# A decoder layer on one core: stacked rows filled to 128, chunk lists for the maxima, paired products, scattered results and a first batch with its own plan

**Profile.** The page is one execution under the profiler, slowest core; times in us unless marked ns, Lnnn a source line. Parts: engine busy times, 40 slices in busy tenths (PEclk is TensorE's granted clock), DMA queues, the critical chain, the costliest instruction groups (busy, mean ns, idle before and its releaser), DMA issues.

```text
span 1382.2 us, 23604 instructions
## 1 busy us (share of the span) xinstructions
PE 1058.7 (77%) x8674; PEld 542.3 (39%) x8674; DVE 734.5 (53%) x1864; ACT 705.1 (51%) x1371; POOL 400.8 (29%) x583
## 2 busy tenths in 40 slices
PE   1374458689949895999498985899489999998670
PEld 1132224334524452445344452445234444433460
DVE  2021247366727673767365763667276778881223
ACT  0231223467637673757365663676367667776110
POOL 0242413052305231523142240523052221110225
PEclk7656658799979897989796896999798899998795
DMA  5371444144414441344225421643144211110232
GB/s 161 110 232 46 143 156 146 55 150 151 121 51 148 158 122 66 110 158 147 77 83 163 124 93 46 183 149 104 57 154 150 79 49 49 62 36 2 74 98 58
DMA packets 124529, 149.24 MB, mean 108 GB/s; under 512 B 10767, under 2 KB 113011, under 8 KB 120959
## 3 DMA queue, kind: packets, MB, share of 16 engines
q1 hardware_dynamic: 121599, 144.23, 32.7%
q0 software_dynamic: 2816, 3.51, 0.9%
HBM read 92.50 MB, written 55.16 MB: 107 GB/s over the span
## 4 chain that ended last, share of the span: by engine, by line
PE 43%; DMA 27%; SPq 11%; POOL 10%; issue 4%; DVE 3%; ACT 3%; POOLq 0%; DVEq 0%; ACTq 0%
PE bank L984 37%; DMA sk<-d_sk 9%; DMA d_rel<-qe 5%; PE bank L1040 5%; DMA d_sk<-qkp 4%; DMA qs<-d_m 4%; SPq L421 3%; DMA d_m<-mp 2%; SPq L443 2%; SPq L447 2%; POOL ktmp L369 2%; DMA bias_raw<-d_rel 2%; POOL kp L373 2%; POOL kp L371 1%; POOL kp L367 1%
## 5 line engine op out<-in xcount | busy, mean ns | idle before, releaser
L820 DVE TENSOR_REDUCE mx<-bank 128x1 f32<-128x512 f32 x768 | 512.9, 688 | 333.2 <-PE bank L984 329.4
L684 ACT ACTIVATE pr<-bank 128x512 f32<-128x512 f32 x832 | 484.5, 598 | 249.3 <-PE bank L984 237.1
L984 PE MATMUL bank<-qs,ks_raw 75*128 75x256 bf16 x1664 | 331.2, 284 | 20.9 <-DMA qs<-d_m 20.9
L984 PE MATMUL bank<-ks_raw,qs 72*128 72x512 bf16 (+1 forms) x1024 | 333.2, 357 | 15.5 <-DVE mx L820 15.4
L984 PE MATMUL bank<-pr,vb 128*9 128x256 f32 x3328 | 272.8, 401 | 0.5 <-ACT pr L684 0.4
L603 POOL TENSOR_TENSOR zp<-zp,smx 128x512 f32<-128x512 f32 x128 | 133.1, 1040 | 389.8 <-DVE smx L858 389.5
L984 PEld LDWEIGHTS bank<-qs,ks_raw 75*128 75x128 bf16 x1664 | 163.0, 101 | 136.9 <-issue 21.2
L984 PEld LDWEIGHTS bank<-ks_raw,qs 72*128 72x128 bf16 x1024 | 91.3, 100 | 233.7 <-DVE mx L820 123.4
L984 PE MATMUL bank<-estack,sq 72*128 72x256 bf16 x256 | 56.7, 308 | 162.8 <-DMA sk<-d_sk 155.8
L858 DVE CUSTOM_DVE_ANT_0 zp<-bank,bias_raw 128x256 f32<-128x256 f32 x256 | 97.7, 419 | 148.0 <-PE bank L984 104.4
L721 ACT COPY qe<-bank 128x512 f32<-128x512 f32 x128 | 75.5, 591 | 193.1 <-PE bank L984 156.8
(11 more groups left out here) (170 smaller groups left out, 883.9 us busy)
## 6 DMA issues: line engine op xcount, KB each, us to landing
d_rel<-qe SPq DMA_DIRECT2D x128, 256.0 KB, 4.3
bias_raw<-d_rel SPq DMA_DIRECT2D x64, 512.0 KB, 5.0
ks_raw<-d_k SPq DMA_DIRECT2D x32, 902.2 KB
d_k<-kp SPq DMA_DIRECT2D x24, 401.0 KB, 5.5
ctxs<-in_ctx_dram SPq DMA_DIRECT2D x8, 768.0 KB, 13.2
sq<-d_sq SPq DMA_DIRECT2D x24, 192.0 KB
sk<-d_sk SPq DMA_DIRECT2D x8, 576.0 KB
qs<-d_q SPq DMA_DIRECT2D x96, 48.0 KB
```

The lines of the kernel that those rows point to most:

```text
L684: nc.scalar.activation(pr[:, n % NPR, :], b_sc[n % 3][:, :], ACT.Exp, scale=SCALE).then_inc(s_ex, 1)
L820: nc.vector.tensor_reduce(mx4[:, h, st, c % NFC:c % NFC + 1], bank[:, 0:CH], AX, ALU.max).then_inc(s_mr, 1)
L984: return nc.tensor.matmul(dst, lhsT, rhs, start=start, stop=stop, skip_group_check=shared)
```

**Starting point.**

| | us |
|---|---|
| median of three runs | 1382.08 (1378.27 to 1388.65) |
| profiled execution | 1383.98 |
| its span | 1382.2 |
| first and last cross scores (matmuls of `qs` with `ks_raw` by 256 columns) | 230.5, 1266.4 |
| busy: TensorE, VectorE, ScalarE, GpSimd | 1058.7, 734.5, 705.1, 400.8 |
| mean granted clock of TensorE | 0.84 |
| moved by DMA | 149.24 MB |

**Reference program.**

```python
x = _layernorm(x + self_attention(x))            # 8 x 256 x 128, 16 heads of 8
x = _layernorm(x + cross_attention(x, ctx))      # keys and values from ctx, 8 x 1601 x 128
x = _layernorm(x + experts(x))                   # 8 experts, at most 320 tokens each

# self attention: relative positions are added twice
att_rel_pos = jnp.einsum('bhsd,pd->bhsp', q, pos_emb_k)
att_pos = jnp.take_along_axis(att_rel_pos, att_idxs, axis=3)
att = softmax((q @ k.T + att_pos + att_pos) / sqrt(8));  y = (att @ v) @ Wp.T
# cross attention: softmax over 1601 keys
out = (softmax(q @ k.T / sqrt(8)) @ v) @ Wo.T
# experts: argmax of softmax(t @ Wr), first come first served up to the capacity
eout = relu(ein @ W1) @ W2
comb = where(kept, eout[flat], t);  out = comb * where(kept, pmax, 1)
```

**Change tried.** The stacks of query, key and position rows keep 72 rows of parts (75 with the maxima) but stand in tiles of 128 partitions whose other rows are zero or unused by the other operand, and matmuls take all 128 rows. The scratch layout is ordered by head dimension first, and the stacks of self attention are loaded by groups of four heads, each with its own semaphore, instead of a whole batch at once. The rows of the maxima go from GpSimd's tile straight to the stack. Side jobs use up to seven banks while the attention leaves them free. Chunks are given to the steps by lists, up to three in a step, and products are made for two tiles at a time. The first batch has a plan of its own, 69 steps long. Experts' results carry the token's number and go straight from each expert to the output.

```diff
+    LEAD = 22
+    AHEAD = 106
+    WHEN = {
+        "ctxT": (11.5, 13, 22, 24),
+        "kp": (13.5, 14.5, 23.5, 26),
+        "vp": (55.5, 56.5, 57, 58.75),
+        "qe": (13.5, 15.5, 17.5, 19.5, 22.5, 24, 26, 28.5, 29.5, 35, 35.5, 37.5, 40.5, 42.5, 44.5, 46.5),
+        "sc": (30, 32, 34, 36, 39, 40, 43, 45.5, 48.5, 49.75, 52, 54, 57.75, 59.25, 61.25, 63.75),
...
+        "mT": (-9, 4, 17, 30),
+    }
+    def ahead(b):
+        k0 = SLOTS * b - AHEAD
+        if b > 1:
+            at(k0 - 28, "xload", b)
+            at(k0 - 26, "cload", b)
+            at(k0 - 14, "sqstore", b)
+            for g in range(NQ):
+                at(k0 - 10 + 9 * g, "sqload", b, g)
...
+    FIRST = {
+        "xT": (0,),
+        "qk": (0.25,),
...
+        "sqload": (2, 7.5),
...
     for b in range(B):
-        k0 = SLOTS * b - AHEAD
+        if b == 0:
+            ahead_of_all(-69)
+        else:
+            ahead(b)
-        at(k0 + 5, "sqstore", b)
-        at(k0 + 6, "sqload", b)
...
+        ring = (6, 7, 0, 1, 2, 3, 4) if j < -LEAD else (6, 7, 0, 1, 2) if j < -2 else (6, 7)
...
-        d_sk = nc.dram_tensor("d_sk", (B, NP, HD, H, S), bf16).ap()
+        d_sk = nc.dram_tensor("d_sk", (B, HD, NP, H, S), bf16).ap()
-        sk = sb("sk", [KR, H, S], bf16)
+        sk = sb("sk", [P, H, S], bf16)
...
+            def load_by_first(b, rows, scratch, heads, done):
+                sp.dma_start(rows[0:KR, heads].rearrange("r h s -> r (h s)"),
+                             scratch[b, :, :, heads].rearrange("d a h s -> (d a) (h s)").unsqueeze(1)
+                             .to_broadcast([HD * NP, NP, (heads.stop - heads.start) * rows.shape[2]])
+                             ).then_inc(done, 16)
+            def load_by_second(b, rows, scratch, heads, done):
                 for c in range(NP):
+                    sp.dma_start(rows[c:KR:NP, heads].rearrange("r h s -> r (h s)"),
+                                 scratch[b, :, c, heads].rearrange("d h s -> d (h s)").unsqueeze(1)
+                                 .to_broadcast([HD, NP, (heads.stop - heads.start) * rows.shape[2]])
+                                 ).then_inc(done, 16)
-                        wait_full(sp, "sc", b - 1, H - 1)
-                        wait_full(sp, "qe", b - 1, H - 1)
-                    load_by_first(b, sq[:], d_sq, s_sst)
-                    load_by_second(b, sk[:], d_sk, s_sst)
+                        wait_full(sp, "sc", b - 1, arg * QH + QH - 1)
+                        wait_full(sp, "qe", b - 1, arg * QH + QH - 1)
+                    load_by_first(b, sq, d_sq, heads, s_sst[arg])
+                    sp.wait_ge(s_skd, 16 * NP * (b + 1))
+                    load_by_second(b, sk, d_sk, heads, s_kst[arg])
...
                 if name == "mload":
-                    sp.wait_ge(s_md, 16 * (NQ * b + arg + 1))
-                    wait_past(sp, s_pv, TT * (NQ * (b - 1) + arg + 1))
-                    sp.dma_start(qs[KR:KM, arg * QH:(arg + 1) * QH, :].rearrange("r h s -> r (h s)"),
-                                 d_m[b, :, arg * QH:(arg + 1) * QH].rearrange("c h t s -> c (h t s)")
-                                 ).then_inc(s_ml[arg], 16)
+                    for c in range(NP):
+                        sp.wait_ge(s_mp, 4 * (NQ * b + arg) + (1, 3, 4)[c])
+                        sp.dma_start(qs[KR + c:KR + c + 1, arg * QH:(arg + 1) * QH, :]
+                                     .rearrange("r h (t s) -> r (h t) s", t=ST), mp[:, c, :]).then_inc(s_ml[arg], 16)
...
             for j in range(J0, J1):
-                a, c = units(j)
+                a, c, d = units(j)
...
-                attend(j)
+                unit(d)
+                t = j % TT
+                if t % 2:
+                    attend(j - 1)
+                if t % 2 or t == TT - 1:
+                    attend(j)
...
+            def scatter(e, tiles):
+                pool.wait_ge(s_res, e + 1)
+                for r in tiles:
+                    n = min(P, CAP - r * P)
+                    nc.gpsimd.indirect_dma_start(
+                        out=out.rearrange("b s d -> (b s) d"), out_offset=bass.IndirectOffsetOnAxis(
+                            ap=ein[0:n, e, r, D + 1:D + 2].bitcast(i32), axis=0),
+                        in_=res[0:n, e % NRES, r, :], in_offset=None, bounds_check=B * S - 1,
+                        oob_is_err=False).then_inc(s_es[e % NRES], 16)
```

More of the change, by code:

```diff
@@ L52, in decoder_layer, with in_two, jobs @@
     assert UQ == 2 * TT
-    AHEAD = 108
+    AHEAD = 106
     plan = {}
     def at(j, name, b, arg=0):
-        plan.setdefault(j, []).append((name, b, arg))
-    QE0 = 10
+        plan.setdefault(math.floor(2 * j), []).append((j, name, b, arg))
+    def in_two(j):
+        return [[job[1:] for job in sorted(plan.get(2 * j + i, ()), key=lambda job: job[0])] for i in range(2)]
+    def jobs(j):
+        one, two = in_two(j)
+        return one + two
+    QE0 = 13
+    WHEN = {
+        "ctxT": (11.5, 13, 22, 24),
[10 rows of a table added]
+        "soT": (69,),
+        "wp": (70,),
+        "norm1": (71.5,),
+        "x1T": (72.5,),
+        "cq": (73.5,),
+        "coT": (2,),
+        "xo": (3,),
+        "norm2": (4,),
+        "x2T": (5.5,),
+        "rl": (6,),
+        "rexp": (7,),
+        "choose": (8,),
+        "cum": (10.5,),
+        "place": (11.75,),
+        "mT": (-9, 4, 17, 30),
+        "co": (26.75, 52.75),
+    }
@@ new lines, in decoder_layer @@
+    BESIDE = {"qk": "qksplit", "kp": "ksplit", "sc": "sub", "wp": "dev1", "cq": "qsplit"}
+    def ahead(b):
[6 more added lines that the diff above has]
+                at(k0 - 10 + 9 * g, "sqload", b, g)
+        for name in ("xT", "qk", "v")[0 if b > 1 else 3:] + (
+                     "ctxT", "kp", "vp", "qe", "sc", "pt", "pv", "so", "soT", "wp", "norm1", "x1T",
+                     "cq"):
+            for arg, when in enumerate(WHEN[name]):
+                at(k0 + when, name, b, arg)
+                if name in BESIDE:
+                    at(k0 + when, BESIDE[name], b, arg)
+        at(k0 + 30, "kstore", b)
+        for g in range(NQ):
+            last = [k0 + when for when in WHEN["qe"][QH * g:QH * (g + 1)]]
+            at(math.floor(last[1]) + 1, "relstore", b, 2 * g)
+            at(math.floor(last[3]) + 1, "relstore", b, 2 * g + 1)
+            at(math.floor(last[3]) + 3, "biasload", b, g)
+            at(k0 + 68 + TT * g, "kload", b, g)
+            at(k0 + max(79, 69 + TT * g), "qload", b, g)
+        at(k0 + math.floor(WHEN["cq"][0]) + 2, "qstore", b)
@@ new lines, in decoder_layer @@
+    FIRST = {
+        "xT": (0,),
+        "qk": (0.25,),
+        "wrest": (0.5,),
+        "v": (0.75,),
+        "ctxT": (1, 2, 3, 6),
[7 rows of a table added]
+        "soT": (35.5,),
+        "wp": (37,),
+        "norm1": (38.5,),
+        "x1T": (39,),
+        "cq": (40.25,),
+        "relstore": (10.1, 10.6, 12.1, 12.6, 14.1, 15, 16.1, 17),
+        "biasload": (13, 13.1, 17.1, 20.75),
+        "xload1": (-3.5,),
+        "cload1": (10,),
+        "xT1": (10,),
+        "qk1": (13.25,),
+        "v1": (13.5,),
+        "sqstore1": (14,),
+        "sqload1": (18, 22.5, 26.5, 36),
+        "sqload": (2, 7.5),
+        "kstore": (17.5,),
+        "onesload": (24,),
+        "kload": (21,),
+        "qload": (42,),
+        "pads": (-3.9, 1),
+        "blanks": (28,),
+        "numbers": (62,),
+    }
@@ new lines, in ahead_of_all @@
+    def ahead_of_all(z):
+        for name, places in FIRST.items():
+            b, name1 = (1, name[:-1]) if name[-1] == "1" and name != "norm1" else (0, name)
+            for arg, when in enumerate(places):
+                at(z + when, name1, b, arg)
+                if name1 in BESIDE:
+                    at(z + when, BESIDE[name1], b, arg)
+        at(z + FIRST["qk"][0], "fills", 0)
+        at(z + FIRST["qk"][0], "sqstore", 0)
+        at(z + FIRST["wrest"][0], "skstore", 0)
+        at(z + FIRST["wrest"][0], "eload", 0)
+        at(z + FIRST["cq"][0] + 0.5, "qstore", 0)
+        for g in range(1, NQ):
+            at(-AHEAD + 68 + TT * g, "kload", 0, g)
+            at(-AHEAD + max(79, 69 + TT * g), "qload", 0, g)
@@ L78, in decoder_layer @@
-        at(k0 + 24, "kstore", b)
-        for g in range(NQ):
[L80 to L94, removed]
+        for g in range(NQ):
+            m0 = SLOTS * b + WHEN["mT"][g]
@@ L110, in decoder_layer @@
[L110 to L120, removed]
+            at(math.floor(m0) + 4, "mload", b, g)
+        for i in range(NQ // 2):
+            at(SLOTS * b + WHEN["co"][i], "co", b, i)
@@ new lines, in decoder_layer @@
+        for name in ("coT", "xo", "norm2", "x2T", "rl", "rexp", "choose", "cum", "place"):
+            at(f0 + WHEN[name][0], name, b)
+        at(f0 + WHEN["xo"][0], "dev2", b)
+        at(f0 + WHEN["place"][0] + 1, "disp", b)
+    for b in range(B - 1):
+        at(STEPS - 19 + b, "stat3", b)
+        at(STEPS - 11 + b, "norm3", b)
+    at(STEPS - 12, "dev3", 0)
+    at(STEPS - 3, "prestore", 0)
```

(182 more changed lines are left out.)

514 lines of the change are left out of this document (269 added, 245 removed), and 23 rows, old and new, of tables (CHUNKS, FIRST, FIRST_CHUNKS, SHARES).

**After the run.** The edit saved 26.0% of the run time.

The changed kernel takes 1022.41 us (median; 1020.71 to 1026.66), 0.740 of the time before, 95% interval 0.738 to 0.742. In ten runs of the kernel before, the median was 1381.39 us. The span of its profiled execution is 1022.4 us, at a mean granted clock of 0.962 instead of 0.84.

What follows compares the result with a forecast made beforehand. The prediction took TensorE to set the time in the long middle stage. From 1382 us it took 110 and 10 (waits), 30 (clock), 20 (pairs, chunk lists), 100 (first batch) and 31 (end): 1081, given as 1080 us, range 1025 to 1150.

Steps and rivals of the forecast that it cites:

- Waits in the middle stage: TensorE's waits in the middle stage: six for the key stack nearly vanish, about 110 us, and 10 of 20.9 for the maxima.
- The clock: TensorE's granted clock, 0.84 in the whole run, falls less often once long waits go: 30 us less.
- Paired products and chunk lists: Attention steps: products of two tiles at a time and fitted chunk lists may give 20 us more.
- Zero rows up to 128: Matmuls on the stacks: filling up to 128 rows with zeros is priced at nothing.
- The first batch: Ahead of the middle stage: 69 steps, seven banks, shorter chain; first scores at 130 us instead of 230.5, 100 us less.
- The end: After the last expert matmul: 41 us fall to about 10 as experts' rows finish earlier, a gain of 31 us.
- The other side: Strided stack loads land late, every group waits 37.6 us, ending near 1500 us; slower by over 1% given 0.02.

**Why the prediction was too cautious.**

The prediction said much faster, 1080 us with a lower bound of 1025, and the kernel took 1022.4. The direction was right, and so was the mechanism as far as it went: waits of TensorE for its stacks, and the clock that they cost. Two terms of the sum were much too small, the clock and the paired products.

**The main cause.** 231 of the 360 us of span that went are in the middle stage, between the first and the last cross attention scores: 1035.9 us before, 804.9 after. TensorE sets that stage. Before, it stood idle for 142.3 us there, 101.8 of them in six waits for the key stack of self attention and 19.3 in waits for the maxima, and lost another 66.6 us because its clock was at the lower level in the waits and for about 5 us after each. After, the waits for the stack and the maxima are 0.2 us and the loss 1.1. These waits give 120.9 us and the clock 65.5, and products made in pairs give 36 to 39 by a run: 222 to 225 of the 231 us.

**Why the waits were there.** Two causes, each shown by a run. The first is the form of the loads. Transfers that repeat their rows three times, 24 rows for the key stack, moved at a DMA share of 0.19, as much as three of 16 engines, and a store of 64 KB behind one took 11.2 us to land instead of the median 2.7. With that form changed for the key stacks in the kernel before, and nothing else, it took 1259.6 us instead of 1384.4: 125 us, a third of the whole gain. The waits for the maxima nearly vanished too, from 19.3 to 1.7 us, without a change to their own transfers. The Trainium skill, page "DMA: Bandwidth & Descriptors", section "Rules for kernel authors", says that a small outermost dimension, such as a leading broadcast of c copies, confines a transfer to at most c engines. The trace agrees: three copies, and a share of three sixteenths. The waits for the maxima show that large loads so confined also held up small transfers: their store landed after a median of 4.5 us, and of 3.3 with the new form. The second cause is the place. With the loads in their new form, but the stack loaded whole only after the last self scores of the batch before, the changed kernel took 1088.2 us, 66 more than with its four groups each loaded as its rows come free: 56.5 us of waits and 10.8 of lower clock. In the middle stage the form was worth 98 us in the kernel before, and in the changed kernel the place was worth 68 and the pairs 39, each changed alone. That is 205 of the 231 us; the other 26 have no run of their own.

**Waits in the middle stage:** forecast to shrink by 120 us, 110 for the key stack and 10 for the maxima. Those waits fell by 120.9, 101.8 and 19.1. The sum is right partly by luck, since the two errors of 8 and 9 us cancel. The reason given, loading by groups and early, was only a part of it; the prediction did not see the form of the transfers, nor that a dear wait for the stack began with a store that landed late.

**The clock:** forecast to give 30 us back. This is the term that was mis-sized most: summed over stretches of 2 us of the middle stage, as busy time times the missing share of the clock, it was 65.5 us. The prediction set the mean clock of the run, 0.84, beside 0.91 and 1.00 and gave no working from these to 30 us. A mean does not give it: by the 0.89 of the middle stage and its 893.7 busy us, 98 us would be lost, because the mean also counts the lower clock while TensorE waits, which costs nothing.

**Paired products and chunk lists:** forecast at 20 us. With single products put back the kernel took 1061.4 us, so pairing alone is worth 36 to 39. The starts in the two timelines give the same: 0.21 us for each of 192 pairs is 40 us. Of this the kernel before shows only the turn into such products, 0.09 us a time or 17 us in all; that two in a row are faster than two single ones shows in the changed kernel alone. The Trainium skill, page "TensorEngine Tiling (Array Packing)", section "Key Properties", says that a change of the tiling mode drains TensorE. The trace agrees that a turn costs, 0.09 us ahead of each product, but that is less than half of what a pair saves; the rest is that a pair streams in 0.98 us instead of twice 0.55.

These two terms are 35.5 and 16 to 19 us too small, and account for 52 to 55 of the 61 us by which the middle stage was missed (forecast 170, measured 231). The sum had no term for the rest. In the traces TensorE's waits for VectorE fell from 19.9 to 3.9 us there, and 5.2 us of waits for ScalarE came up. No run tried these apart, nor the chunk lists, so the rest stays open.

**Zero rows up to 128:** priced at nothing. Nearly right: with 72 and 75 rows the kernel took 1029.2 us, 6.8 more, and 4.2 more than a kernel on the same chip that differs from the changed one only in the way of the maxima. The middle stage took 809.5 us instead of 804.9.

**The first batch:** forecast 100 us, measured 103.3, with the first cross scores at 127.2 us instead of 230.5. The new form of the loads gave 19 of it in the run on the kernel before. The rest is seen in the traces alone: its own plan, the seven banks and the shorter chain were not tried apart.

**The end:** forecast 31 us, measured 25.5. The last expert matmul ends at 1006.55 us, and 15.9 us follow it, not 10. Each scatter of up to 128 rows takes GpSimd about 1 us with 0.2 to 0.6 between, and the expert before is still being finished when TensorE is done:

```profile
995.33 11.22 PE L1278 MATMUL bank<-ks_raw 128*128 128x128 f32 x80
...
1010.72 0.89 POOL L874 TENSOR_TENSOR ks_raw<-ks_raw,minus_half 128x3 f32<-128x3 f32 x1
1011.72 0.86 DVE L1056 TENSOR_SCALAR ks_raw<-ks_raw 128x128 f32<-128x128 f32 x3 [2.03 <-POOL ks_raw L874]
...
1015.95 0.91 POOL L865 DMA_INDIRECT out_dram<-ks_raw,bias_raw  x1 [0.30 <-issue]
```

**The other side,** new transfers so slow that every group waits 37.6 us, had no sign in the trace: no wait for a self attention stack is left in the middle stage. Its price did not add up either: sixteen such waits are 602 us, which from 1081 ends near 1680 us and not near 1500.

**What to carry to other kernels.**

When TensorE waits for a load, read the DMA share of just that stretch. A low share while TensorE does nothing (0.19 here) can mean that the transfer uses few engines, and a changed form can be worth more than an earlier place: 125 us here, from three lines. Price a wait of TensorE with what its clock loses behind it, summed in short stretches and not from a mean, and look at the starts in the timeline to see what a change of matmul kind costs. Compare the numbers of weight loads and matmuls before idle time is read from a trace: here 136 missing records made some 17 us of it.

**What the runs showed of the hardware.**

- Large loads that repeat their rows three times, at a share of 0.19, delay others: a store behind one landed after 11.2 us, median 2.7, and eleven waits of up to 2.5 us for transfers of 6 KB fell to three of up to 0.7 when only the key stacks' loads changed form. The longest landing of such a store then fell from 12.1 to 7.3 us, though the median rose to 4.3.
- Short waits can be enough for the lower clock. In the kernel before TensorE waited 1.98 us, worked for 1.6 and waited 2.48, up to 306.85, and its clock stood at 0.50 until about 311 us while it was busy throughout. With waits of 9.4 us in six places the work so lost was 1.8 us each.
- Eight quarter-array products in a row take 0.55 us, sixteen take 0.98, at the full clock.
